# Two token tiles dense through all experts, six tiles sorted by expert through DRAM: a fused attention and top-2 expert layer on one core

## The chip, the core and the metric

The kernel runs on one core of one Trainium2 chip. The metric is the device time of one execution, in microseconds. The kernel before was timed in three runs, and one further execution was taken by the hardware profiler; the views quoted below come from that one. Engines are named as in the profile: PE is TensorE (PEld its weight loads), DVE is VectorE, ACT is ScalarE, POOL is GpSimd, SP is SyncE, which here only issues transfers.

## The reference

Input x has 1024 tokens of 512 columns. The layer is two residual blocks:

```python
x = x + attention(layernorm(x))
x = x + experts(layernorm(x))
```

Attention has 32 heads of 128 columns with decaying linear attention, a gate and an output projection. The expert block has 8 experts, each a 512 by 512 matrix with a bias, and picks the top 2 of them for each token:

```python
logits = x @ W_gate + b_gate
_, top_idx = jax.lax.top_k(logits, TOP_K)
y_all = jax.nn.relu(jnp.einsum('bsd,edh->bseh', x, W_e) + b_e)
y = jnp.take_along_axis(y_all, top_idx[..., None], axis=2)
return y.mean(axis=2)
```

So only 2 of the 8 expert outputs of a token enter the result.

## The kernel before, in words

Tokens are worked in 8 tiles of 128. All large products keep single precision by splitting: a matrix is cut into a rounded high part (made by ACT) and a low part (the rest, made by DVE), and `three` (lines 736 to 740) adds three matmuls: high by low, high by high, low by high.

**Attention.** A phase per head: in phase g the engines project head g, attend for head g-1 and add the output projection of finished pairs of heads into `yacc`. Phases 0 to 3 are written out, phases 4 to 31 are a loop of two phases a turn, phases 32 and 33 drain. While a phase runs, SP loads the next weights into `raw`, ACT and DVE split them into `wh` and `wl`.

**Between attention and experts.** PE makes the last pair's output projection in 8 `out_tile` steps (six matmuls each) into four banks `ps_out`. ACT and POOL scale the earlier sum `yacc` by the norm factor `rs` and add it to `xs`; DVE adds the last pair (`x2`, line 665), takes mean and variance, and ACT writes the normalised tile into `yacc`. PE turns it (`transpose_x`, four 128 by 128 transposes), ACT and DVE split it into `xh` and `xl`. Gate logits for half of the tokens at once are 12 matmuls (`logits`), turned back by `turn_logits`; `choose` on DVE ranks the 8 logits of each token and writes `route`, which is 0.5 for the two chosen experts and 0 for the others.

**Experts.** The order is expert by expert, tile by tile: 8 times 8 jobs. A job is 12 matmuls of 512 columns into one of the four banks (`expert_tile`); DVE adds the bias (`add_bias`, line 694), ACT takes relu times `route` (`weigh`, line 485), POOL adds the result to `xs` (line 343). SP loads expert e+2 into `raw` when expert e is split. After the last expert SP writes each tile of `xs` out.

Each engine works its own list of instructions in the order written; a semaphore wait holds up all that stands behind it on that engine. DMAs are all issued by SP; POOL issues none.

Of the kernel before, what the change touches and what calls it, by code (L numbers as in the profile page):

```python
# [9 lines left out]
F32R = mybir.dt.float32r  # L27
ACT = mybir.ActivationFunctionType
AX_X = mybir.AxisListType.X

P = 128
# [16 lines left out]
LAST = HEADS + 2  # L48
FIRST = 4

# [31 lines left out]
def layer(nc, x, weights, experts, head_consts, w_gate, b_gate, b_exp, tri, out):  # L82
    with ExitStack() as ctx:
        def sb(name, shape, dt=F32):
            return ctx.enter_context(nc.sbuf_tensor(name, shape, dt))

# [5 lines left out]


        xs = sb("xs", [P, TILES, HID])
        yacc = sb("yacc", [P, TILES, HID])
        xh = sb("xh", [P, HC, TOKENS], F32R)
        xl = sb("xl", [P, HC, TOKENS], F32R)
        raw = [sb(f"raw{j}", [P, HC, WCOLS]) for j in range(2)]
        wh = [sb(f"wh{j}", [P, HC, WCOLS], F32R) for j in range(2)]
        wl = [sb(f"wl{j}", [P, HC, WCOLS], F32R) for j in range(2)]  # L100
        qT = [sb(f"qT{j}", [P, TOKENS]) for j in range(2)]
        kT = [sb(f"kT{j}", [P, TOKENS]) for j in range(2)]
        gT = [sb(f"gT{j}", [P, TOKENS]) for j in range(2)]
        qdT = [sb(f"qdT{j}", [P, TOKENS]) for j in range(2)]
        v = sb("v", [P, TILES, 2 * HD])
        cst = [sb(f"cst{j}", [P, CCOLS]) for j in range(2)]
        kn_sb = sb("kn", [P, HD])
        pm_sb = sb("pm", [P, P])
        kv = [sb(f"kv{j}", [P, HD]) for j in range(2)]
        sq = [sb(f"sq{j}", [P, HALF]) for j in range(2)]  # L110
        gt = [sb(f"gt{j}", [P, HALF]) for j in range(2)]
        gh = [sb(f"gh{j}", [P, TOKENS], F32R) for j in range(2)]
        gl = [sb(f"gl{j}", [P, TOKENS], F32R) for j in range(2)]
        sqacc = sb("sqacc", [P, TOKENS])
        ident = sb("ident", [P, P])
        ones = sb("ones", [P, 2])
# [9 lines left out]
        wgh = sb("wgh", [P, HC, P], F32R)  # L126
        wgl = sb("wgl", [P, HC, P], F32R)
        bg = sb("bg", [EXPERTS, 1])
        tri_sb = sb("tri_sb", [P, EXPERTS, EXPERTS])
        lg = sb("lg", [P, TILES // 2, EXPERTS])  # L130
        more = sb("more", [P, TILES // 2, EXPERTS, EXPERTS])
        same = sb("same", [P, TILES // 2, EXPERTS, EXPERTS])
        rank = sb("rank", [P, TILES, EXPERTS])
        route = sb("route", [P, EXPERTS, TILES])

        bias = [v[:, 2 * j:2 * j + 2, :].rearrange("p a b -> p (a b)") for j in range(2)]
        z, relu = gt, sq
        wg = qT[0][:, 0:HC * P].rearrange("p (c n) -> p c n", c=HC)
        lgT = qT[1][0:EXPERTS, :]


# [6 lines left out]
        ps_out = [ps_vo, ps_proj[0], ps_proj[1], ps_kv]  # L148

# [5 lines left out]
        bias_in = [sem(f"bias_in{j}") for j in range(2)]  # L155
# [12 lines left out]
        wg_hi = sem("wg_hi")  # L168
        wg_lo = sem("wg_lo")
# [19 lines left out]
        y_scaled = sem("y_scaled")  # L189
        y_based = sem("y_based")  # L190
# [3 lines left out]
        logit_ready = sem("logit_ready")  # L194
        logit_turned = sem("logit_turned")
        rms_done = sem("rms_done")
        logit_done = sem("logit_done")
        routed = sem("routed")
        f_done = sem("f_done")
        z_ready = sem("z_ready")  # L200
        relu_ready = sem("relu_ready")
        f_added = sem("f_added")
        step = sem("step")

        block = ctx.enter_context(nc.Block())
        G1 = TILES // 2
        G2 = 2
        GROUPS = TILES // G2
        SCALED = 3
        SPLITS = HC * (LAST // 2)  # L210

        def expert_splits(e):

            return SPLITS + HC * (e // 2 + e % 2)

# [811 lines left out]
```

## Time and profile before

| | us |
|---|---|
| median of 3 runs | 1378.31 |
| the three runs | 1378.35, 1378.31, 1376.97 |
| span of the profiled execution, first to last instruction | 1375.4 |
| PE busy in it | 1340.6 |

For the profiled execution the profile gives the span alone; the median of the runs stands 2.9 us above it. Most of the span is the head loop, up to about 1152 us; the steps between attention and experts and the first expert take up to about 1220 us, the other seven experts the rest.

### The profile page before, as it was taken

What the parts mean: (1) busy time and instruction counts of PE and PEld (TensorE: products, weight loads), DVE (VectorE), ACT (ScalarE), POOL (GpSimd) and SP (SyncE); (2) the same over time, 40 slices, a digit from 0 to 9 for tenths busy, and PEclk for the clock granted to TensorE, in tenths of its full rate; (3) what the DMA queues carried; (4) which work ended last, traced back from release to release, by engine and by line L of the source; (5) the groups of instructions that cost most, each with busy time, mean ns of one, the idle gap of its engine ahead of it and who ended that gap; (6) DMA issues with size and microseconds to landing.
All of it is one profiled execution on the core that took longest, in us unless ns stands there. A gap on an engine that the chain in (4) does not pass through costs nothing.

```text
span 1375.4 us, 21522 instructions
## 1 busy us (share of the span) xinstructions
PE 1340.6 (97%) x7664; PEld 1161.8 (84%) x7664; DVE 521.5 (38%) x1078; ACT 479.9 (35%) x972; POOL 293.2 (21%) x218
## 2 busy tenths in 40 slices
PE   5999999999999999999999999999999997899998
PEld 4898888888888888888889898989898986678886
DVE  6233333333333333434343424243433336743332
ACT  3333333333333333333333333323333334433332
POOL 3111111111111111111111111111111113344444
PEclk9999999999999999999999999999999999999999
DMA  4111111111111111110101111111111112012111
GB/s 185 39 43 43 43 42 42 42 42 42 42 42 42 42 42 42 41 34 26 35 33 42 42 42 42 42 42 42 42 42 42 42 42 85 0 39 77 40 45 62
DMA packets 16988, 63.11 MB, mean 46 GB/s; under 512 B 1728, under 2 KB 5824, under 8 KB 12608
## 3 DMA queue, kind: packets, MB, share of 16 engines
q1 hardware_dynamic: 16960, 62.74, 13.0%
q8 instruction: 17, 0.28, 0.1%
q14 instruction: 11, 0.09, 0.0%
HBM read 60.64 MB, written 2.10 MB: 46 GB/s over the span
## 4 chain that ended last, share of the span: by engine, by line
PE 82%; issue 8%; POOL 7%; DVE 1%; ACT 0%; DMA 0%; POOLq 0%; SPq 0%; ACTq 0%; DVEq 0%
PE ps_proj L738 13%; PE ps_proj L740 13%; PE ps_proj L739 13%; PE ps_vo L738 9%; PE ps_vo L739 9%; PE ps_vo L740 9%; POOL xs L343 6%; PE ps_o L816 4%; PE ps_s L768 4%; PE ps_o L821 4%; PE ps_kv L811 3%; PE ps_t L766 2%; POOL xs L334 1%; POOL yacc L331 1%; DMA xs<-x 0%
## 5 line engine op out<-in xcount | busy, mean ns | idle before, releaser
L738 PE MATMUL ps_proj<-xl,wh 128*128 128x512 f32 x768 | 324.5, 423 | 1.9 <-DVE xl L558 1.9
L740 PE MATMUL ps_proj<-xh,wl 128*128 128x512 f32 x768 | 302.4, 394 | 0.0
L739 PE MATMUL ps_proj<-xh,wh 128*128 128x512 f32 x768 | 300.1, 391 | 0.0
L389 ACT ACTIVATE kn<-ps_t,cst 128x128 f32<-128x128 f32 x252 | 92.8, 368 | 516.8 <-PE ps_t L766 516.7
L601 DVE TENSOR_TENSOR pm<-ps_s,cst 128x128 f32<-128x128 f32 x252 | 73.4, 291 | 374.3 <-PE ps_s L768 374.3
L298 POOL TENSOR_TENSOR sqacc<-sqacc,sq 128x512 f32<-128x512 f32 x64 | 82.7, 1293 | 537.0 <-ACT sq L373 537.0
L310 POOL TENSOR_TENSOR qdT<-qT,cst 128x512 f32<-128x512 f32 x64 | 97.5, 1524 | 404.1 <-ACT qT L421 216.9
L738 PE MATMUL ps_vo<-wl,xh 128*128 128x256 f32 (+1 forms) x576 | 181.0, 314 | 2.5 <-DVE wl L563 2.5
L740 PEld LDWEIGHTS ps_proj<-xh,wl 128*128 128x128 f32 x768 | 144.5, 188 | 34.2
L740 PE MATMUL ps_vo<-wh,xl 128*128 128x256 f32 (+1 forms) x576 | 171.2, 297 | 0.0
L739 PE MATMUL ps_vo<-wh,xh 128*128 128x256 f32 (+1 forms) x576 | 170.7, 296 | 0.0
L738 PEld LDWEIGHTS ps_proj<-xl,wh 128*128 128x128 f32 x768 | 145.6, 190 | 24.0 <-DVE xl L558 2.8
L739 PEld LDWEIGHTS ps_proj<-xh,wh 128*128 128x128 f32 x768 | 145.8, 190 | 22.7
L619 DVE SCALAR_TENSOR_TENSOR kv<-kv,cst,ps_kv 128x128 f32<-128x128 f32 x192 | 66.7, 347 | 222.0 <-PE ps_kv L811 222.0
L563 DVE TENSOR_TENSOR wl<-raw,wh 128x640 fp32r<-128x640 f32 (+1 forms) x160 | 129.4, 809 | 14.5 <-ACT wh L362 14.5
L362 ACT ACTIVATE wh<-raw 128x640 fp32r<-128x640 f32 (+1 forms) x164 | 117.2, 716 | 0.0
L738 PEld LDWEIGHTS ps_vo<-wl,xh 128*128 128x128 f32 x576 | 110.5, 192 | 6.0 <-DVE wl L563 2.9
L739 PEld LDWEIGHTS ps_vo<-wh,xh 128*128 128x128 f32 x576 | 110.8, 192 | 3.0
L740 PEld LDWEIGHTS ps_vo<-wh,xl 128*128 128x128 f32 x576 | 110.2, 191 | 2.8
L738 PE MATMUL ps_vo<-wl,gh 128*128 128x512 f32 x244 | 107.1, 439 | 1.9 <-DVE xs L665 1.9
L343 POOL TENSOR_TENSOR xs<-xs,sq 128x512 f32<-128x512 f32 x64 | 83.9, 1315 | 110.6 <-ACT sq L485 110.6
L816 PE MATMUL ps_o<-pm,v 128*128 128x128 f32 x504 | 97.6, 275 | 1.2 <-DVE pm L601 1.2
(120 smaller groups left out, 2045.0 us busy)
## 6 DMA issues: line engine op xcount, KB each, us to landing
raw<-weights SPq DMA_DIRECT2D x34, 1280.0 KB, 5.8
raw<-experts SPq DMA_DIRECT2D x7, 1024.0 KB, 6.7
cst<-head_consts SPq DMA_DIRECT2D x32, 129.5 KB, 2.1
xs<-x SPq DMA_DIRECT2D x8, 256.0 KB, 5.6
v<-b_exp SPq DMA_DIRECT2D x8, 256.0 KB, 3.5
out<-xs SPq DMA_DIRECT2D x8, 256.0 KB, 2.0
qT<-w_gate SPq DMA_DIRECT2D x1, 256.0 KB
tri_sb<-tri SPq DMA_DIRECT2D x1, 32.0 KB
```

Source lines behind the costliest of these rows:

```text
L298: nc.gpsimd.tensor_tensor(sqacc[:, cols], sqacc[:, cols], sq[k][:, :], ALU.add).then_inc(sq_added, 1)
L310: nc.gpsimd.tensor_tensor(qdT[j][:, cols].rearrange("p (c i) -> p c i", i=P), qT[j][:, cols].rearrange("p (c i) -> p c i", i=P), cst[j][:, ...
L343: nc.gpsimd.tensor_tensor(xs[:, t, :], xs[:, t, :], relu[n % 2][:, :], ALU.add).then_inc(f_added, 1)
L362: nc.scalar.activation(wh[j][:, c, 0:cols], raw[j][:, c, 0:cols], ACT.Copy).then_inc(w_hi[j], 1)
L389: nc.scalar.activation(kn[:, :], pst[:, 0:HD], ACT.Copy, scale=cst[prev][:, KD:KD + 1]).then_inc(kn_ready, 1)
L563: nc.vector.tensor_tensor(wl[j][:, c, 0:cols], raw[j][:, c, 0:cols], wh[j][:, c, 0:cols].bitcast(F32), ALU.subtract).then_inc(w_lo[j], 1)
L601: nc.vector.tensor_tensor(pm[:, :], pss[:, 0:P], cst[prev][:, MASK:MASK + P], ALU.mult).then_inc(pm_ready, 1)
L619: nc.vector.scalar_tensor_tensor(kv[(s + 1) % 2][:, :], kv[s % 2][:, :], cst[prev][:, BD:BD + 1], ps_kv[:, 0:HD], ALU.mult, ALU.add).then_ ...
L738: nc.tensor.matmul(ps, stat[0], mov[1], start=first, stop=False)
L739: nc.tensor.matmul(ps, stat[0], mov[0], start=False, stop=False)
L740: return nc.tensor.matmul(ps, stat[1], mov[0], start=False, stop=last)
L816: last = nc.tensor.matmul(o, vs, pm[:, :], start=True, stop=s == 0)
```

## The change

The expert block is rebuilt. Tiles 0 and 1 go through all 8 experts as before (16 jobs, `dense_job`). For tiles 2 to 7 the kernel finds the row at which each token stands in the region of each of its two experts (`choose`, `places`, `place`), and POOL scatters the normalised rows there, by indices, into a DRAM buffer `sorted_rows` (12 indirect DMAs). Then 19 blocks of 128 sorted rows are worked, each with one expert: one block for every expert at a fixed place, and 11 blocks whose row and expert come from a table that DVE computes (`table`), read by SP and PE into registers. SP loads a block, PE turns it, ACT and DVE split it, PE makes the 12 matmuls, DVE adds the bias, ACT halves and takes relu, and SP writes the block back over its rows. When all 19 are back, POOL gathers each token's two rows (12 indirect DMAs), and DVE adds them to `xs`. The number of blocks does not depend on the data.

Around this: the loop of heads ends two phases earlier and phases 30 and 31 are written out; in each looped phase SP also clears 384 rows of `sorted_rows` by a copy of zeros (26 copies of 768 KB); all experts are loaded to places of their own, over the attention buffers that come free, and the low part is made in the place of the load; POOL makes the low part of three experts; the earlier sum is no longer added to `xs` by POOL, but the last pair is added into `yacc` (`add_last`) and `x2` reads it there; logits are made tile by tile (four matmuls of 8 columns).

The diff, its core:

```diff
 FIRST = 4
+PEELED = HEADS - 2
+REGION = TOKENS
+DENSE = 2
+SPARSE = TILES - DENSE
+JOBS = DENSE * EXPERTS
+BLOCKS = TOP_K * SPARSE + EXPERTS - 1
+FIXED = EXPERTS
+MOVED = BLOCKS - FIXED
+BLANK = 3
...
+                        row = g.times(BLANK * P, -FIRST * BLANK * P)
+                        sp.dma_start(sorted_rows[bass.ds(row, BLANK * P), :], blank).then_inc(blanked, 16)
...
+            def load_expert(i):
+
+                if i in (1, 2):
+                    sp.wait_ge(proj_done, BANKS * HEADS)
+                elif i in (3, 4):
+                    sp.wait_ge(o_done, 2 * HEADS)
+                    sp.wait_ge(gt_ready, 2 * HEADS)
+                else:
+                    sp.wait_ge(y_done, TILES * HEADS // 2)
+                sp.dma_start(er[:, WALK[i], :, :], experts[WALK[i]]).then_inc(ex_in[i], 16)
...
+            def load_block(b):
+
+                j = b % 3
+                if b >= FIXED:
+                    rows[b] = sp.value_load(row_of[0:1, b - FIXED:b - FIXED + 1], min_val=0, max_val=ROWS - P)
+                    e = sp.value_load(expert_of[0:1, b - FIXED:b - FIXED + 1], min_val=0, max_val=EXPERTS - 1)
+                else:
+                    rows[b], e = WALK[b] * REGION, WALK[b]
+                if b >= 3:
+                    sp.wait_ge(bt_done, b - 2)
+                sp.dma_start(xblk[j][:, :], sorted_rows[bass.ds(rows[b], P), :]).then_inc(xblk_in[j], 16)
+                load_bias(EXPERTS + b, e)
...
+            def store_block(b):
+
+                n = JOBS + b
+                sp.wait_ge(relu_ready, n + 1)
+                sp.dma_start(sorted_rows[bass.ds(rows[b], P), :], y[n % 4]).then_inc(y_sent[n % 4], 16)
...
+            sp.wait_ge(scattered, 16 * TOP_K * SPARSE)
+            for b in range(3):
+                load_block(b)
+            for b in range(BLOCKS):
+                if b == FIXED - 3:
+                    sp.wait_ge(table_ready, 2)
+                if b + 3 < BLOCKS:
+                    load_block(b + 3)
+                store_block(b)
+                if b == 3:
+                    for t in range(DENSE):
+                        sp.wait_ge(f_added, JOBS - DENSE + t + 1)
+                        sp.dma_start(out[t * P:(t + 1) * P, :], xs[:, t, :]).then_inc(out_sent, 16)
...
+            def expert_lo(i):
+
+                for c in range(HC):
+                    pool.wait_ge(ex_hi, HC * i + c + 1)
+                    nc.gpsimd.tensor_tensor(el[:, WALK[i], c, :], er[:, WALK[i], c, :],
+                                            eh[:, WALK[i], c, :].bitcast(F32), ALU.subtract).then_inc(ex_lo_pool, 1)
...
+                need(pool, f_added, n - DENSE + 1)
+                nc.gpsimd.tensor_tensor(xs[:, t, :], xs[:, t, :], y[n % 4], ALU.add).then_inc(f_added, 1)
...
+            def scatter(m):
+
+                pool.wait_ge(idx_ready, m)
+                for t in range(m * G2, (m + 1) * G2):
+                    for k in range(TOP_K):
+                        nc.gpsimd.indirect_dma_start(
+                            sorted_rows[:, :], bass.IndirectOffsetOnAxis(ap=idx[:, t, k:k + 1], axis=0),
+                            yacc[:, t, :], None).then_inc(scattered, 16)
+
+            expert_lo(2)
+            add_expert(0)
+            add_expert(1)
+            expert_lo(4)
+            add_expert(2)
+            add_expert(3)
+            pool.wait_ge(blanked, 16 * (PEELED - FIRST))
+            scatter(1)
+            add_expert(4)
+            add_expert(5)
+            expert_lo(6)
+            add_expert(6)
+            add_expert(7)
+            scatter(2)
+            for n in range(8, 11):
+                add_expert(n)
+            scatter(3)
+            for n in range(11, JOBS):
+                add_expert(n)
+
+            for j in range(4):
+                pool.wait_ge(y_sent[j], 16 * len([b for b in range(BLOCKS) if (JOBS + b) % 4 == j]))
+            for t in range(DENSE, TILES):
+                for k in range(TOP_K):
+                    nc.gpsimd.indirect_dma_start(landed[:, TOP_K * (t - DENSE) + k, :], None, sorted_rows[:, :],
+                                                 bass.IndirectOffsetOnAxis(ap=idx[:, t, k:k + 1], axis=0),
+                                                 ).then_inc(gathered[t], 16)
...
+            split_expert(1)
+            roots(slice(0, TILES), 3)
+            split_expert(2)
+            x2_norm(0)
+            for t in range(DENSE):
+                tile_hi(t)
+            for t in range(DENSE):
+                turned(t)
+            split_expert(3)
+            x2_norm(1)
+            weigh(0)
+            turned(2)
+            turned(3)
+            split_expert(4)
+            for n in range(1, 4):
+                weigh(n)
+            x2_norm(2)
+            split_expert(5)
+            turned(4)
+            turned(5)
+            for n in range(4, 8):
+                weigh(n)
+            x2_norm(3)
+            split_expert(6)
+            turned(6)
+            turned(7)
+            weigh(8)
+            split_expert(7)
+            for n in range(9, JOBS - 2):
+                weigh(n)
+            block_hi(0)
+            weigh(JOBS - 2)
+            block_hi(1)
+            weigh(JOBS - 1)
+            for b in range(BLOCKS):
...
+            def place(m):
+
+                tiles = slice(m * G2, (m + 1) * G2)
+                dve.wait_ge(place_done, m)
+                at_slot = ps_r[m % 2][:, PLACE:PLACE + G2 * EXPERTS]
+                link(nc.vector.tensor_tensor(slot[:, :, :], at_slot.rearrange("p (a b) -> p a b", a=G2),
+                                             sel[:, tiles, :], ALU.mult))
+                link(nc.vector.tensor_reduce(total[:, :], slot[:, :, :], AX_X, ALU.add))
+                link(nc.vector.tensor_reduce(idx[:, tiles, 1], slot[:, :, :], AX_X, ALU.max))
...
+            split_expert(1)
+            add_last(0)
+            add_last(1)
...
+            link(nc.vector.tensor_scalar(rs[:, :], rs[:, :], 0.5, None, ALU.mult))
+            moments(0)
+            add_last(2)
+            normalised(0)
+            for t in range(3, 6):
+                add_last(t)
+            for t in range(DENSE):
+                tile_lo(t)
+            moments(1)
             choose(0)
...
+            normalised(1)
+            add_bias(0)
+            add_bias(1)
+            add_last(6)
+            add_last(7)
+            split_expert(3)
+            add_bias(2)
+            add_bias(3)
+            moments(2)
             choose(1)
...
+            normalised(2)
+            place(1)
+            for n in range(4, 8):
+                add_bias(n)
+            moments(3)
+            choose(2)
+            normalised(3)
+            place(2)
+            split_expert(5)
+            for n in range(8, 11):
+                add_bias(n)
+            choose(3)
+            add_bias(11)
+            place(3)
+            split_expert(7)
+            add_bias(12)
+            add_bias(13)
+            table()
+            block_lo(0)
+            add_bias(14)
+            block_lo(1)
+            add_bias(15)
+            for b in range(BLOCKS):
+                if b + 2 < BLOCKS:
+                    block_lo(b + 2)
+                add_bias(JOBS + b)
+
+            for t in range(DENSE, TILES):
+                dve.wait_ge(gathered[t], 16 * TOP_K)
+                for k in range(TOP_K):
+                    nc.vector.tensor_tensor(xs[:, t, :], xs[:, t, :], landed[:, TOP_K * (t - DENSE) + k, :],
+                                            ALU.add).then_inc(combined, 1)
+                    if k + 1 < TOP_K:
+                        dve.wait_ge(combined, 2 * (t - DENSE) + k + 1)
...
+            def products(n, k, e):
+
+                for c in range(HC):
+                    last = three(ps_out[n % 4][:, :], (bh[k][:, c, :], bl[k][:, c, :]),
+                                 (eh[:, bass.ds(e, 1), c, :], el[:, bass.ds(e, 1), c, :]), c == 0, c == HC - 1)
+                last.then_inc(f_done, 1)
+
+            def dense_job(n):
+
+                i, t = n // DENSE, n % DENSE
+                if i == 0:
+                    pe.wait_ge(bl_ready, t + 1)
+                if t == 0:
+                    wait_lo(pe, i)
                 if n < 4:
...
+                    pe.wait_ge(y_added, TILES * (HEADS // 2 - 1) + n + 5)
                 else:
                     pe.wait_ge(z_ready, n - 3)
...
+            def turn_block(b):
+
+                pe.wait_ge(xblk_in[b % 3], 16 * (b // 3 + 1))
+                if b >= 2:
+                    pe.wait_ge(bl_ready, DENSE + b - 1)
+                else:
+                    pe.wait_ge(xT_ready, TILES - 1 + b)
                 for c in range(HC):
...
+                    last = nc.tensor.transpose(ps_o[b % 2][:, c * P:(c + 1) * P],
+                                               xblk[b % 3][:, c * P:(c + 1) * P], ident[:, :])
+                last.then_inc(bt_done, 1)
+
+            def expert_block(b):
+
+                e = WALK[b] if b < FIXED else pe.value_load(expert_of[0:1, b - FIXED:b - FIXED + 1],
+                                                            min_val=0, max_val=EXPERTS - 1)
+                pe.wait_ge(bl_ready, DENSE + b + 1)
+                pe.wait_ge(z_ready, JOBS + b - 3)
+                products(JOBS + b, 2 + b % 2, e)
 
             for t in range(2):
                 transpose_x(TILES + t)
             out_tile(TILES - 1)
...
+            dense_job(0)
+            logits(0)
+            logits(1)
+            for n in range(1, 4):
+                dense_job(n)
+            transpose_x(TILES + 2)
+            transpose_x(TILES + 3)
+            dense_job(4)
+            logits(2)
+            logits(3)
+            dense_job(5)
+            dense_job(6)
+            places(1)
             transpose_x(TILES + 4)
...
             transpose_x(TILES + 5)
...
+            dense_job(7)
+            logits(4)
+            logits(5)
+            dense_job(8)
+            dense_job(9)
+            places(2)
             transpose_x(TILES + 6)
...
             transpose_x(TILES + 7)
...
+            dense_job(10)
+            logits(6)
+            logits(7)
+            dense_job(11)
+            dense_job(12)
+            places(3)
+            for n in range(13, JOBS - 1):
+                dense_job(n)
+            turn_block(0)
+            dense_job(JOBS - 1)
+            turn_block(1)
+            for b in range(BLOCKS):
+                if b == FIXED:
+                    pe.wait_ge(table_ready, 2)
+                expert_block(b)
+                if b + 2 < BLOCKS:
+                    turn_block(b + 2)
 
 
```

## Rows read from the trace of the kernel before

**Rows 1.** The page: span and busy shares of the engines.
```profile
span 1375.4 us, 21522 instructions
...
PE 1340.6 (97%) x7664; PEld 1161.8 (84%) x7664; DVE 521.5 (38%) x1078; ACT 479.9 (35%) x972; POOL 293.2 (21%) x218
```

**Rows 2.** Windows: from:to, length, busy (x count) by engine, granted clock, DMA share, GB/s.
```profile
155.00:225.00 70.00, 70.00 (x417) 61.29 (x417) 25.56 (x54) 24.25 (x52) 11.29 (x8) 1.00 0.11 39
1152.50:1178.40 25.90, 17.45 (x81) 13.30 (x81) 18.98 (x42) 10.12 (x17) 19.09 (x14) 0.93 0.30 102
1178.40:1220.00 41.60, 37.29 (x160) 29.21 (x159) 25.02 (x55) 15.80 (x27) 10.84 (x8) 0.92 0.02 5
1217.00:1219.00 2.00, 2.00 (x7) 1.54 (x6) 0.59 (x1) 1.16 (x3) 2.00 (x2) 0.50 0.10 37
```

**Rows 3.** Timeline of PE: start, length, instruction, [idle before, releaser].
```profile
1155.43 1.84 PE L890 MATMUL ps_t<-ones,sqacc 128*128 128x2 f32 x16
...
1183.09 0.66 PE L748 MATMUL ps_o<-ident,yacc 128*128 128x128 f32 x4
1183.50 0.48 PE L738 MATMUL ps_proj<-wl,xh 128*128 128x512 f32 x1
...
1186.70 0.48 PE L738 MATMUL ps_s<-xl,wgh 128*128 128x512 f32 x1
...
1189.35 0.40 PE L740 MATMUL ps_s<-xh,wgl 128*128 128x512 f32 x1
...
1198.55 0.39 PE L738 MATMUL ps_vo<-wl,xh 128*128 128x512 f32 x1
...
1201.27 0.39 PE L738 MATMUL ps_proj<-wl,xh 128*128 128x512 f32 x1
```

**Rows 4.** Timeline of PE: waits between the attention and the experts.
```profile
1168.43 0.79 PE L738 MATMUL ps_proj<-wl,gh 128*128 128x512 f32 x1 [3.06 <-DVE xs L665]
...
1215.49 0.50 PE L738 MATMUL ps_vo<-wl,xh 128*128 128x512 f32 x1 [2.47 <-DVE wl L563]
```

**Rows 5.** Groups by line and shape: count, busy us, mean ns, idle before.
```profile
L694 DVE TENSOR_TENSOR gt<-ps_proj,v 128x512 f32<-128x512 f32 x32 | 22.0, 691 | 50.1 <-PE ps_proj L740 49.3 <-ACT sq L485 0.9
...
L485 ACT ACTIVATE sq<-gt,route 128x512 f32<-128x512 f32 x64 | 46.2, 724 | 111.6 <-DVE gt L694 101.2 <-DVE route L683 9.2 <-POOL xs L343 1.2
...
L343 POOL TENSOR_TENSOR xs<-xs,sq 128x512 f32<-128x512 f32 x64 | 83.9, 1315 | 110.6 <-ACT sq L485 110.6
...
L331 POOL TENSOR_SCALAR yacc<-yacc,rs 128x512 f32<-128x512 f32 x5 | 7.8, 1566 | 0.0
```

**Rows 6.** Timeline of DVE: last gated pass, routing, splits beside POOL and alone.
```profile
1154.66 0.75 DVE L583 SCALAR_TENSOR_TENSOR gl<-gt,cst,gh 128x512 fp32r<-128x512 f32 x1 [0.79 <-ACT gh L379]
...
1196.79 0.43 DVE L677 TENSOR_TENSOR more<-lg 128x256 f32<-128x256 f32 x1
...
1200.76 1.23 DVE L563 TENSOR_TENSOR wl<-raw,wh 128x512 fp32r<-128x512 f32 x1
...
1220.79 0.68 DVE L563 TENSOR_TENSOR wl<-raw,wh 128x512 fp32r<-128x512 f32 x1
```

**Rows 7.** Timeline, the last microseconds on PE and POOL.
```profile
1369.34 0.39 PE L740 MATMUL ps_kv<-wh,xl 128*128 128x512 f32 x1
...
1371.29 1.26 POOL L343 TENSOR_TENSOR xs<-xs,sq 128x512 f32<-128x512 f32 x1 [1.43 <-ACT sq L485]
```

**Rows 8.** The page: DMA issues, count, size, median us from issue to landing.
```profile
v<-b_exp SPq DMA_DIRECT2D x8, 256.0 KB, 3.5
out<-xs SPq DMA_DIRECT2D x8, 256.0 KB, 2.0
```

**Rows 9.** Landing of x (line 230); issue and register steps of line 248.
```profile
DMA to landing us min/median/max: 2.6/3.5/4.1
...
L248 SPq DMA_DIRECT2D raw<-weights x32: 328/333/435, 19.7 to 1112.2; - x32
L248 SPq FUSED_REGOPS  x28: 46/46/46, 153.1 to 1112.1; - x28
```

More of the change, by code:

```diff
@@ L125, in layer @@
         negm = sb("negm", [P, TILES])
[L126 to L139, printed above, removed]
+        wg = sb("wg", [P, HC, EXPERTS])
+        bg = sb("bg", [P, EXPERTS])
+        rc = sb("rc", [P, RCOLS])
+        route = sb("route", [P, DENSE, EXPERTS])
+        lg = sb("lg", [P, 2, EXPERTS])
+        more = sb("more", [P, 2, EXPERTS, EXPERTS])
+        same = sb("same", [P, 2, EXPERTS, EXPERTS])
+        rank = sb("rank", [P, 2, EXPERTS])
+        sel = sb("sel", [P, TILES, EXPERTS])
+        cum = sb("cum", [P, TILES + 1, EXPERTS])
+        slot = sb("slot", [P, 2, EXPERTS])
+        total = sb("total", [P, 2])
+        idx = sb("idx", [P, TILES, TOP_K], U32)
+        over = sb("over", [1, EXPERTS])
+        upto = sb("upto", [1, EXPERTS])
+        grid = sb("grid", [1, 16, EXPERTS])
+        owner = sb("owner", [1, 16])
+        prior = sb("prior", [1, 16])
+        row_of = sb("row_of", [1, 16], I32)
+        expert_of = sb("expert_of", [1, 16], I32)
+        sorted_rows = nc.dram_tensor("sorted_rows", (ROWS, HID), F32, kind="Internal").ap()
+        z = gt
+        bias = [spare_bias[:, :], yacc[:, 0, :], yacc[:, 1, :]]
+        y = [sq[0][:, :], sq[1][:, :], spare_y[0][:, :], spare_y[1][:, :]]
         ps_proj = [psum(f"ps_proj{j}") for j in range(2)]
@@ L647, in _, with split_expert, add_last, x2 @@
                 phase(Phase(FIRST + 1, r))
-            for g in (HEADS, HEADS + 1):
+            for g in range(PEELED, HEADS + 2):
                 phase(Phase(g))
+            def split_expert(i):
+                for c in range(HC):
+                    expert_lo(i, c)
+            def add_last(t):
+                dve.wait_ge(y_done, TILES * (HEADS // 2 - 1) + t + 1)
+                nc.vector.tensor_tensor(yacc[:, t, :], yacc[:, t, :], ps_out[t % 4][:, :], ALU.add).then_inc(y_added, 1)
+            def x2(t):
+                dve.wait_ge(y_added, TILES * (HEADS // 2 - 1) + t + 1)
+                link(nc.vector.scalar_tensor_tensor(xs[:, t, :], yacc[:, t, :], rs[:, t:t + 1], xs[:, t, :],
+                                                    ALU.mult, ALU.add))
@@ L861, in _ @@
                 phase(Phase(FIRST + 1, r))
[L862 removed]
+            for g in range(PEELED, HEADS + 1):
+                phase(Phase(g))
             def out_tile(t):
                 if t == 0:
[L867 removed]
+                    pe.wait_ge(w_lo[1], SPLITS + HC)
                     pe.wait_ge(kv_ready, KVN * HEADS)
@@ new lines, in places @@
+            def places(m):
+                pe.wait_ge(sel_ready, m + 1)
+                if m == 1:
+                    pe.wait_ge(consts_made, 1)
+                if m == GROUPS - 1:
+                    nc.tensor.matmul(ps_r[m % 2][:, COUNT:COUNT + EXPERTS], ones[:, :], cum[:, TILES, :],
+                                     start=True, stop=True)
+                for t in range(m * G2, (m + 1) * G2):
+                    spot = ps_r[m % 2][:, PLACE + (t % G2) * EXPERTS:PLACE + (t % G2 + 1) * EXPERTS]
+                    nc.tensor.matmul(spot, before_me[:, :], sel[:, t, :], start=True, stop=False)
+                    last = nc.tensor.matmul(spot, ones[:, :], cum[:, t, :], start=False, stop=True)
+                last.then_inc(place_done, 1)
```

584 lines of the change are left out of this document (317 added, 267 removed).

## The prediction

> **What bounds the kernel now.** First the page: PE is busy 97% of a span of 1375.4 us, and no other engine reaches half of it [rows 1]. Next the same busy time cut by stage: in the loop of heads PE is busy for all of the stretch, at full clock; from 1152.5 to 1220 us it is busy for 54.7 of 67.5 us, so 12.8 are idle [rows 2]. Then PE's timeline: from one expert job to the next it is 2.72 us, 12 matmuls of 0.23 us, without a gap [rows 3]. So the expert stage lasts as many times 2.72 us as there are jobs, and the stretch ahead of it is set by waits of PE for DVE [rows 4]. Where jobs go away, time goes down by 2.72 us each, as long as the new steps do not become the chain.
>
> The sum is made against the profiled span. The median of the runs, 1378.3, stands 2.9 us above it, and I add that difference back.
>
> **What is removed and what PE gets instead.** Jobs: 64 before, 16 + 19 = 35 after, the same 12 matmuls each. 29 x 2.72 = 78.9 us less [rows 3]. That count is fixed in the code, whatever tokens choose which expert.
>
> PE adds the turning of 19 blocks. A turned tile takes 0.41 us between neighbours (1183.09 to 1183.50), so 7.8 [rows 3]. Gate logits were 2 x 2.8 us (1186.70 to a matmul's pace behind 1189.35); they become 32 matmuls with a few columns, for which the norm sums are the nearest row, 1.84 us for 8, 0.23 each: 7.4. The places are 13 such matmuls, 3.0 [rows 3]. Together PE gets 12.6 us back.
>
> **The loop of heads** I cost at nothing. The clearing copies are queued on SP behind the weight load of the same phase and far ahead of the next; PE has no idle time there, and DMA is busy 11% [rows 2]. If they did delay a weight load, PE would show it at a phase's start. The two phases written out hold the same instructions. Lighter splits in phase 32 may give tenths.
>
> **From the attention to job 0.** POOL's scaling and adding of the earlier sum goes; instead DVE adds the last pair into `yacc` and reads it again, and ahead of that splits expert 0 (four passes of 0.68) [rows 6]. On DVE: last gated pass to 1155.4 [rows 6], four splits and two adds to 1159.7, seven small steps of 0.2 to 1161.5, two tiles of sum and moments to 1166, where POOL splits an expert beside it: DVE passes with both inputs in SBUF took 1.23 instead of 0.68 beside POOL [rows 6]. Then `add_last(2)` and the normalising steps to 1168.4, ACT to 1170, transposes, `out_tile(7)` at half clock after a wait of over 4 us. Job 0 starts near 1173, against 1178.4 before, where the third of the windows begins [rows 2].
>
> **The 15 dense jobs up to the first block.** PE's own work is 15 x 2.72 = 40.8, logits 7.4, places 3.0, six turned tiles 2.5: 53.7 us. But for each of four pairs of tiles DVE must run a chain in which PE's next piece waits: sum and moments (about 4), `choose` at half of the width that took 0.43 a step, 2.4 [rows 6], the normalising steps 1.2, two ACT passes 1.5, and between them bias adds of 0.69 that wait for ACT (0.72 each) and splits [rows 5]. That is 11 to 14 us a round, against some 11 us of PE work placed between. I take 2 to 3 us a round, and 2.6 once more where job 10 waits for DVE's split of the sixth expert: 13 in all. Job 14 ends at 1239.7.
>
> **The scatter.** The trace has no DMA issued by POOL and no DMA by indices. Let c be POOL's time for one of them, 128 rows of 2 KB. Below, 0.33, which SP takes to issue a transfer [rows 9]; above, two POOL passes over such a tile, 2 x 1.31 = 2.6 [rows 5]. I take 1.57, the POOL pass that reads one number per partition beside a 128x512 tile, as this one reads an index [rows 5].
>
> In a sentence of its own: the Trainium skill, page "DMA: Bandwidth & Descriptors", section "Anatomy of one DMA — SWDGE (gpsimd) path", puts a POOL DMA at a fixed 2.0 us plus bytes over 436 GB/s, nearly all of it completion, with little time to generate descriptors; by it c would be near the low bound and the sum near 1326. No row here shows which.
>
> On POOL `expert_lo(6)` waits for ACT's split of that expert, which stands behind `x2_norm(3)`: start 1219.7, four passes 5.3, two adds 2.6, `scatter(2)` 4c = 6.3, three adds 3.9, `scatter(3)` 6.3: 1244.1. It lands 2.0 later [rows 8]; SP, which waits for all 12, then loads block 0, 2.6 [rows 9]: 1248.7. Everything of SP behind that wait (blocks, their biases, the outputs of tiles 0 and 1) has no earlier customer. PE stands at `turn_block(0)` for 9 us with job 15 queued behind, and its clock falls: after an idle of 2.47 us the matmuls that followed ran at a granted clock of 0.50, which is 1.2 instead of 2.4 GHz [rows 2, 4]. Job 15 then takes about 4.7. The first block starts at 1254.2.
>
> **The blocks.** 19 x 2.72 + 17 x 0.41 = 58.7. ACT and DVE have about 1.4 us of work per block, SP three transfers. SP loads three blocks ahead, a load lands in 2.6 to 3.5 [rows 8, 9]. For the 11 moved blocks SP reads two registers from SBUF and PE one. A register step on SP is 0.05 us [rows 9]; a transfer round trip is 2.0 [rows 8]. With 0.6 us or less per read SP keeps up, with 2 it would add 0.9 per block. I take 2 us in all, range 0 to 10. Blocks end at 1314.9.
>
> **The tail.** Before, from the last matmul's end (1369.73) bias, relu and add end at 1372.55, and the last output closes the span: 5.7 us [rows 1, 7]. After: bias and relu 1.56 [rows 7], the store 2.0 [rows 8], then POOL, which waited for all 19 stores, issues 12 gathers one behind the other: 12 x 1.57 = 18.8. Nothing covers them. The last lands 2.6 later [rows 9], two DVE adds 1.4, output 2.0, closing 0.8: 29.2, so 23.5 more than before.
>
> **The sum.** 1314.9 + 29.2 = 1344.1, that is 31.3 less than 1375.4. By terms: jobs -78.9, PE's new work +12.6, stalls, clock and the earlier start of job 0 +9.5, tail +23.5, registers +2. Predicted time 1378.3 - 31.3 = 1347.
>
> **Rivals.** (a) Cheap indirect DMAs: c = 0.33. The tail loses 14.9, the scatter chain about 6 (then DVE's `place(3)` near 1234 sets it): 1326. For it: nothing of the 256 KB passes through POOL. Against it: POOL's plain passes cost 1.3 to 1.6. Chance 0.27.
> (b) The blocks are set by SP and its loads, because register reads are slow or three transfers of 256 KB per block crowd: up to +10, 1357. For it: the bias load lands in 3.5, not 2.0 [rows 8]. Against it: three blocks of lead. Chance 0.13.
> (c) The other side: POOL needs over 3 us for an indirect DMA. Each further microsecond of c costs 12 in the tail and 8 ahead of the first block, so the gain is gone at c = 1.57 + 31.3/20 = 3.1; at c = 4 it is 1396. For it: POOL must build 128 rows from indices spread over 128 partitions, which no row prices. Against it: POOL's dearest pass over a tile takes 1.57 [rows 5]. Chance 0.09.
> (d) More stalls in the dense part than I count, the clock falling in each round: before, two falls between 1178.4 and 1220 took the mean clock to 0.92 of 41.6 us [rows 2], 1.6 us each; six would cost 10: 1357. Chance 0.13; my own case 0.38.
>
> That POOL's work waits for DVE has a rule too: the Trainium skill, page "SBUF — State Buffer", section "SBUF: two separate sides", says that POOL writes descriptors through the port that it shares with DVE, and that an instruction of the one holds the other off. By it `scatter(3)` beside DVE's `split_expert(7)` would be late by up to four passes; no row here shows a descriptor being written. It belongs to (d).
>
> **How the numbers follow.** The time is that of my own case, 1347. From (a) with a dense part 6 us better, 1320, to c = 2.6, which gives 1347 + 20.6 = 1368, I leave out (c) and the corners. What a measurement of this kernel can tell from no change is 0.2%, 2.8 us. Slower than that needs c over 3.2 or several bounds at once: 0.09. Same 0.02. Faster 0.89.
>
> **What will show it.** PE should have 35 groups of 12 matmuls, 2.72 apart where nothing waits, and one long wait at the turn of block 0, released by a load from `sorted_rows`. POOL's indirect DMAs, issue to issue, give c directly, in the tail 12 in a row. Between blocks 8 and 18 any idle time of PE prices the registers. Wrong would be: PE idle in the loop of heads, blocks more than 3.3 us apart, or gathers that take over 3 us each.

## The result

The changed kernel took 1363.40 us (median of 4 runs, 1361.37 to 1363.86) beside 1378.15 us for the kernel before on the same chip: ratio 0.9893, 95% interval 0.9879 to 0.9907. It is faster by 14.8 us, where 31 were forecast. The direction is the one forecast and the time lies in the stated range of 1320 to 1368 us; the gain is about half the size. The profiled execution spans 1359.6 us where 1344.1 was predicted, 15.5 more.

The page of the changed kernel, the lines that answer to [rows 1]:

```profile
span 1359.6 us, 21239 instructions
...
PE 1281.8 (94%) x7450; PEld 1112.2 (82%) x7450; DVE 530.7 (39%) x1113; ACT 463.5 (34%) x958; POOL 253.5 (19%) x194
```

PE lost 58.8 us of work and the span only 15.8, so new idle time took the difference. The windows of the changed kernel place it (columns as in [rows 2]): the loop of heads, jobs 0 to 14, the way to the first block, the 19 blocks, the tail.

```profile
100.00:1100.00 1000.00, 1000.00 (x5985) 878.95 (x5985) 360.21 (x761) 342.62 (x733) 158.31 (x112) 1.00 0.16 61
...
1174.04:1247.28 73.24, 60.95 (x295) 50.09 (x293) 51.26 (x121) 28.42 (x50) 37.89 (x31) 0.91 0.29 107
1247.28:1257.01 9.73, 5.00 (x21) 4.19 (x21) 5.54 (x6) 1.32 (x2) 5.08 (x5) 0.82 0.52 171
1257.01:1331.07 74.06, 64.75 (x299) 48.78 (x297) 23.88 (x37) 22.87 (x37) 1.48 (x2) 1.00 0.58 187
1331.07:1359.60 28.53, 0.00 (x0) 0.00 (x0) 9.00 (x13) 0.63 (x1) 12.27 (x12) 0.54 0.56 179
```

Against the prediction: the first block starts at 1257.0 (1254.2 predicted, +2.8); the blocks take 74.1 us (60.7 predicted, +13.4); the tail takes 28.5 (29.2 predicted, -0.7). These three make up the 15.5. The clock is full in the block stage, so it is not the clock: PE is idle there for 9.3 of 74.1 us, and the pieces that stand apart no longer overlap at their ends. The chain of waits shows one turn of the loop that makes them (start, length, what):

```profile
1296.19 0.48 PE ps_o L1269 x4
1296.69 0.61 ACT bh L655
...
1297.32 0.06 DVE bl L936
1297.38 0.54 issue
1297.93 0.69 DVE gt L946
...
1298.64 0.64 ACT sq L674
1299.30 0.36 SPq L365
...
1299.70 0.27 SPq L352
...
1300.26 0.68 SPq L353
...
1301.38 2.65 DMA xblk<-sorted_rows
```

Read it downwards: turn of block 11, its two splits (the 0.54 us called "issue" are the rest of DVE's split, a pass of 0.69), then the bias add (`gt`, L946) and the ReLU (`sq`, L674) of block 9, the store of block 9, SP's two register reads for block 13, and the load of block 13, which lands at 1304.03; the turn of block 13 begins at 1304.07. From the turn of block 11 (1296.03) to that of block 13 are 8.04 us, so 4.02 a block, in place of 3.13. No product stands in this loop. It closes because DVE and ACT are given the bias add and ReLU of block b behind the splits of block b+2, and SP is given the load of block b+4 behind the store of block b. The "three blocks of lead" of the prediction are there in the buffers and not in the queues.

Where PE waits for rows, its own register read shows up too. The timeline of PE, and the steps of the line that reads the expert (count, min/median/max ns):

```profile
1287.56 0.66 PE L1269 MATMUL ps_o<-ident,xblk 128*128 128x128 f32 x4 [0.42 <-DMA xblk<-sorted_rows]
1289.02 0.49 PE L1046 MATMUL ps_vo<-el,bh 128*128 x1 [0.81 <-issue]
```
```profile
L1275 PEldq TENSOR_LOAD <-expert_of x11: 298/703/870, 1287.6 to 1326.2; - x11
L1275 PEldq FUSED_REGOPS  x11: 151/151/168, 1288.5 to 1326.6; - x11
```

This left three theories. **Chain:** the order of the queues makes the loop above. **Reads:** the register reads, 0.87 us on PE and 1.25 on SP per moved block by the medians of their steps, are the price. **Crowding:** three transfers of 256 KB per block set the pace. I first took the loop of the chain to be one of three blocks with PE's products and its read in it. The expectations below are worked out from that, and the first two runs showed that this was the wrong loop; the loop of two blocks above was read off the chain afterwards.

### The profile page after: what moved, and what is told of

It reads as the page before. It is cut to its first block, busy times and chain, and to the rows that moved or that the text cites. A ratio compares the mean times of both kernels' runs of the same rounds, so it can differ in the third digit from the quotient of the medians.

```text
span 1359.6 us, 21239 instructions
## 1 busy us (share of the span) xinstructions
PE 1281.8 (94%) x7450; PEld 1112.2 (82%) x7450; DVE 530.7 (39%) x1113; ACT 463.5 (34%) x958; POOL 253.5 (19%) x194
## 4 chain that ended last, share of the span: by engine, by line
PE 87%; DVE 4%; DMA 3%; POOL 2%; issue 2%; ACT 1%; SPq 1%; POOLq 0%; DVEq 0%; ACTq 0%
PE ps_proj L1046 14%; PE ps_proj L1048 14%; PE ps_proj L1047 13%; PE ps_vo L1048 9%; PE ps_vo L1046 9%; PE ps_vo L1047 9%; PE ps_o L1129 4%; PE ps_s L1081 4%; PE ps_o L1134 4%; PE ps_kv L1124 4%; PE ps_t L1079 2%; DMA xblk<-sorted_rows 2%; POOL landed L492 1%; DVE xs L873 1%; PE ps_o L1269 1%
## 5 line engine op out<-in xcount | busy, mean ns | idle before, releaser
L1046 PE MATMUL ps_vo<-wl,xh 128*128 128x256 f32 x512 | 154.2, 301 | 0.0
L1048 PE MATMUL ps_vo<-wh,xl 128*128 128x256 f32 x512 | 145.2, 284 | 0.0
L1047 PE MATMUL ps_vo<-wh,xh 128*128 128x256 f32 x512 | 144.5, 282 | 0.0
L758 DVE TENSOR_TENSOR wl<-raw,wh 128x640 fp32r<-128x640 f32 (+1 forms) x128 | 103.1, 805 | 13.3 <-ACT wh L513 13.3
L1046 PEld LDWEIGHTS ps_vo<-wl,xh 128*128 128x128 f32 x512 | 97.8, 191 | 0.4
L1047 PEld LDWEIGHTS ps_vo<-wh,xh 128*128 128x128 f32 x512 | 97.7, 191 | 0.4
L1124 PEld LDWEIGHTS ps_kv<-v,kn 128*128 128x128 f32 x442 | 82.7, 188 | 18.6 <-ACT kT L551 1.0
L1081 PE MATMUL ps_s<-qT,kT 128*128 128x128 f32 x504 | 97.2, 275 | 0.0
L1048 PEld LDWEIGHTS ps_vo<-wh,xl 128*128 128x128 f32 x512 | 97.2, 190 | 0.0
```

The source lines that it names most:

```text
L758: nc.vector.tensor_tensor(wl[j][:, c, cols], raw[j][:, c, cols], wh[j][:, c, cols].bitcast(F32), ALU.subtract).then_inc(w_lo[j], 1)
L1046: nc.tensor.matmul(ps, stat[0], mov[1], start=first, stop=False)
L1047: nc.tensor.matmul(ps, stat[0], mov[0], start=False, stop=False)
L1048: return nc.tensor.matmul(ps, stat[1], mov[0], start=False, stop=last)
L1081: nc.tensor.matmul(pss[:, 0:P], kT[prev][:, cols], qT[prev][:, cols], start=True, stop=True).then_inc(s_done, 1)
L1124: nc.tensor.matmul(ps_kv[:, 0:HD], kn[:, :], vs, start=True, stop=True).then_inc(kv_done, 1)
```

## The experiments

Each ratio is to the kernel before, timed on the same chip as the run; that of the changed kernel is 0.9893, and "by the ratios" means the difference of two ratios times 1377.5 us. Two lengths are given of each run's one profiled execution. The "stage" goes from the turn of block 1 to the end of the last matmul; it is 74.4 us in the changed kernel. The "pace" is the mean time from one turn to the next over turns 9 to 18, in which the moved blocks are worked; it is 4.11 us there.

**TensorE's expert as a constant.**

```diff
-                e = WALK[b] if b < FIXED else pe.value_load(expert_of[...], ...)
+                e = WALK[b % EXPERTS]
```

> Left out: TensorE takes the experts of the 11 moved blocks as constants, so that they are not the ones the table names; SP still reads row and expert from registers. Chain theory (block b+4's rows are asked for only behind store b on SP, store b waits for a bias add and a ReLU that stand behind the next block's split, and TensorE's register read of 0.87 us lies in the same round of three blocks): a round is 3.3 + 0.36 + 1.25 + 0.35 + 2.8 + 0.41 + 0.8 + 2.72 = 12.0 us for three moved blocks; without the read 11.2, so 0.27 less per block, about 3 us in all, and the rest of TensorE's idle time goes to waiting for rows. Rival, reads alone (each register read on TensorE is paid in full): 11 x 0.87 = 9.6 us less. Rival, crowded transfers (the three 256 KB transfers of a block set its period): no change.

Measured: 1362.29 us, ratio 0.9894 [0.9877, 0.9910], that of the changed kernel. The stage is 75.3 us, the pace 4.23. The gaps marked "issue" are gone, and PE's waits for rows between 1255.5 and 1318 went from 4.0 to 9.0 us. A read of 0.87 us per block was taken out and nothing came of it: "reads alone" falls for PE, and so does my loop of three blocks, which had this read in it. The loop of two blocks, read off the chain above, has no read of PE in it and so allows for no change. So did crowding; the later runs tell these two apart.

**Rows and experts as constants on SP too.**

```diff
-                    rows[b] = sp.value_load(row_of[...], ...)
-                    e = sp.value_load(expert_of[...], ...)
+                    rows[b], e = WALK[b % EXPERTS] * REGION + P * (b // EXPERTS), WALK[b % EXPERTS]
```

> Left out: TensorE and SP both take the moved blocks' experts and rows as constants (other rows of the same kind, the same work). Chain theory: a round of three moved blocks is 12.0 - 0.8 - 1.25 = 9.9 us, 3.3 per block, about 8 us less in all; the fixed blocks stay as they are (about 3.5 to 3.7 each, with waits for rows left). Reads alone: 13 us less, every block at 3.13 us. Crowded transfers: under 2 us less.

Measured: 1360.27 us, ratio 0.9879 [0.9863, 0.9896]: some 2 us less than the changed kernel by the ratios, whose intervals overlap, where 8 were expected of the chain and 13 of the reads alone. The stage is 72.7 us, the pace 3.92. No register is read in the stage at all, and it is still some 12 us longer than forecast. SP's reads with their steps are in the loop (1.7 us of the 8.04, from 1299.66, the end of the store's issue, to 1301.38; in this run 0.04). But the loads, now issued closer behind stores and biases, took 4.1 us to land in the median in place of 2.7, which gave most of it back. So crowding is real as a reaction; the loop decides.

**Bias add and ReLU ahead of the next split.** On both engines the two lines of the block loop change places:

```diff
-                if b + 2 < BLOCKS:
-                    block_lo(b + 2)
                 add_bias(JOBS + b)
+                if b + 2 < BLOCKS:
+                    block_lo(b + 2)
```

> In the block loop VectorE's bias add and ScalarE's ReLU of block b stand ahead of the split of block b+2. Chain theory: store b leaves SP 1.9 us earlier, so rows of block b+4 are asked for 1.9 us earlier; the fixed blocks come to 3.13 us each (about 3 us less in all), the moved ones to what TensorE itself needs with its read, 2.72 + 0.41 + 0.8 = 3.93 (about 2 us less): 4 to 5 us less, waits for rows near zero. Reads alone or crowded transfers: no change in the moved blocks.

Measured: 1353.50 us, ratio 0.9828 [0.9812, 0.9845], 9 us less than the changed kernel by the ratios, twice what I expected. The stage is 66.1 us, the pace 3.56. All reads and all bytes are still there. Most of the excess has a place in the timeline: the gap behind the turns of moved blocks, which I had put at 0.8 each, is now 0.46 at the most, and behind six of the ten turns there is next to none. The timeline of PE (turn of block 9, ahead of the first moved block) and the reads of PE's sequencer, the part of PE that takes its instructions in order, show why:

```profile
1284.90 0.60 PE L1269 MATMUL ps_o<-ident,xblk 128*128 128x128 f32 x4
```
```profile
L1275 PEldq TENSOR_LOAD <-expert_of x11: 302/553/682, 1283.2 to 1317.9; - x11
```

The first read began at 1283.2, 1.7 us before the turn that stands ahead of it in PE's order; in the changed kernel it began at 1287.6, with that turn (1287.56). When rows are there early, the sequencer reads the register while products are still queued.

**The load ahead of the store.** Only SP's order is changed.

```diff
-                if b + 3 < BLOCKS:
-                    load_block(b + 3)
+                if b + 4 < BLOCKS:
+                    load_rows(b + 4)
+                if b + 3 < BLOCKS:
+                    load_bias(EXPERTS + b + 3, heads[b + 3])
                 store_block(b)
```

> SP asks for the rows of block b+4 ahead of bias b+3 and store b, so that they no longer stand behind the store; nothing else is moved. Chain theory: the same as with the bias add first, 4 to 5 us less, waits for rows near zero, moved blocks at about 3.93 us. Crowded transfers: the rows are asked for earlier but land later, under 1 us less. Reads alone: no change in the moved blocks.

Measured: 1350.25 us, ratio 0.9800 [0.9784, 0.9817], 13 us less than the changed kernel by the ratios, where 4 to 5 were expected. The stage is 64.1 us, the pace 3.36. Loads landed later (3.9 us in the median, 2.7 before), and PE waited for rows only 1.6 us in the stage. The same loop is opened at another link, with the bias add still behind the split: two ways to open one loop, each enough for most of the gain.

**Biases of 2 KB in place of 256 KB.**

```diff
+                if k < EXPERTS: ...
+                else:
+                    sp.dma_start(bias[k % 3][0:1, :], b_exp[bass.ds(e, 1), :])...
```

> Left out: the biases of the 19 sorted blocks arrive on one partition only (2 KB in place of 256 KB, same issue, same place in SP's queue); the rest of the order is that of the changed kernel. Crowded transfers: a third of the bytes is gone, blocks come to 3.2 us each, 10 us or more less than the changed kernel. Chain theory (the run with the load ahead of the store took 13 us off with the same bytes, so order counts, not bytes): each round of three blocks holds one landing of rows, which may shrink from 2.8 to 3.5 us to some 2.2; 19/3 x 0.7 = about 4 us less at the most, and TensorE goes on waiting for rows.

Measured: 1359.90 us, ratio 0.9872 [0.9857, 0.9887], some 3 us less than the changed kernel by the ratios, whose intervals overlap. The stage is 72.8 us; the pace of the moved blocks stayed at 4.15, and the gain lies in the fixed ones (turns 1 to 9 took 28.6 us in place of 30.9). With a third of the bytes gone the moved blocks are as slow as before, so crowding is not what sets them. The rows landed in 2.7 us in the median in both kernels.

**Both orders.** The edits of the two runs above, together.

> Bias add and ReLU ahead of the next split, and rows asked for ahead of the store. With the load ahead alone TensorE waits for rows only 1.6 us in the whole stage, so the chain theory expects nothing more: within 1 us of that run (about 1350 us). If the stores' lateness still cost something by itself (blocks of y held longer, transfers bunched), up to 2 us less.

Measured: 1347.51 us (5 runs, 1347.13 to 1347.93), ratio 0.9782 [0.9769, 0.9795]: 30 us less than before, the size that was forecast. It beats both kernels. Against the load ahead alone it is 2.5 us less by the ratios, whose intervals overlap, where at most 2 were expected. In the profiles the stage is shorter, 62.0 us against 64.1, and the pace is 3.21; nearly all of this lies in turns 8 to 11, which took 9.7 us in place of 11.9. Its windows, of blocks and tail (the first begins at the second product of block 0; from the first product, 1256.10, the blocks take 61.6 us):

```profile
1256.41:1317.72 61.31, 60.18 (x296) 49.03 (x294) 25.48 (x37) 21.03 (x37) 1.29 (x1) 1.00 0.70 226
1317.72:1345.60 27.88, 0.00 (x0) 0.00 (x0) 8.99 (x13) 0.63 (x1) 12.71 (x12) 0.55 0.60 183
```

The timeline of PE around a moved block in it, and its register read:

```profile
1285.68 0.40 PE L1054 MATMUL ps_vo<-eh,bl 128*128 x1
1285.91 0.60 PE L1275 MATMUL ps_o<-ident,xblk 128*128 128x128 f32 x4
1286.38 0.49 PE L1052 MATMUL ps_proj<-el,bh 128*128 x1
...
1289.24 0.60 PE L1275 MATMUL ps_o<-ident,xblk 128*128 128x128 f32 x4
1289.60 0.48 PE L1052 MATMUL ps_proj<-el,bh 128*128 x1
```
```profile
L1281 PEldq TENSOR_LOAD <-expert_of x11: 300/308/541, 1281.8 to 1312.3; - x11
```

The same 11 reads are there, 308 ns in the median, and from turn to turn of the moved blocks it is 3.2 to 3.3 us. DMA is busier than in the changed kernel, 70% against 58%, and PE waits for rows only once in the stage, 1.13 us at the turn of block 3.

**Both orders, and no register reads.**

> The run with both orders changed, and in it the moved blocks' rows and experts as constants on SP and TensorE (left out: routing of the moved blocks by the table; same amount of work). If a register read on TensorE is hidden as long as products stand queued before it, and on SP as long as rows are asked for early: within 1 us of the run with both orders. Reads alone: 7 us or more less than it (11 reads of 0.87 us on TensorE).

Measured: 1348.04 us, ratio 0.9781 [0.9768, 0.9794], with a stage of 61.9 us. With the loop open the reads cost nothing that can be measured; with the loop in place, taking them out gave some 2 us.

**Dense job 15 ahead of the first turn.** Added to both orders:

```diff
-            for n in range(13, JOBS - 1):
+            for n in range(13, JOBS):
                 dense_job(n)
             turn_block(0)
-            dense_job(JOBS - 1)
             turn_block(1)
```

> The run with both orders changed, and in it dense job 15 ahead of the turn of block 0, on every engine. In the changed kernel TensorE stands 4.7 us before that turn, waiting for the rows that the last four scatters and the first load bring (landed at 1252.0), and does job 15 (3.5 to 4 us at the lower granted clock) only behind it. With job 15 done in that wait the first product of block 0 comes 0.4 + 0.4 + 0.6 + 0.7 = 2.1 us after the turn begins, at about 1254.5 in place of 1257: 2 us less than the run with both orders. If the landing is not what ends the wait, or moves back with it: no change.

Measured: 1347.38 us, ratio 0.9776 [0.9763, 0.9790], no difference from both orders. PE now waits twice, and the second wait takes the place of the job that used to fill it:

```profile
1251.66 1.11 PE L1273 MATMUL ps_o<-ident,xblk 128*128 128x128 f32 x4 [2.08 <-DMA xblk<-sorted_rows]
1254.85 1.11 PE L1273 MATMUL ps_o<-ident,xblk 128*128 128x128 f32 x4 [2.08 <-DMA xblk<-sorted_rows]
```

The rows of block 1 were issued at 1249.78, 0.85 us behind those of block 0 with bias 0 between them, and landed 3.2 us behind. The first product of block 0 started at 1255.62, where 1254.5 was expected; the 1256.2 of the next expectation is the start of its second product.

**Rows 0 to 2 alone.** The biases of blocks 0 and 1 go ahead of SP's wait for the scatters.

> The run with both orders changed and dense job 15 ahead of the turn of block 0, and in it the biases of blocks 0 and 1 asked for ahead of SP's wait for the scatters, so that rows 0, 1 and 2 go out first and alone. In the run with job 15 first the gain was lost because rows 1, asked for behind bias 0, landed at 1254.85, 3 us behind rows 0. If crowding of the first loads is what held them: rows 1 land before turn 0 is done, the first product of block 0 starts at about 1253.7 in place of 1256.2, and the whole is 2 to 2.5 us less than with both orders. If the first landings are late for another cause (the scatters' own writes): no change.

Measured: 1345.99 us, ratio 0.9774 [0.9761, 0.9788]. The second wait is gone (both turns run together at 1252.60), and the first product starts at 1254.67, 0.95 us earlier than in the run before; 1253.7 was expected. Rows 0 went out 0.93 us later than there (1249.86 for 1248.93), though the last scatter began at the same time within 0.04 us; why is not shown. Of the 2 to 2.5 us expected the median shows 1.5 against another chip's runs, the ratios 1.1, and the intervals overlap: the landing is shown, the gain in time is not resolved. In the profiles the scatters of different runs come at times up to 2.7 us apart (last scatter at 1244.29 with both orders, 1247.00 with six gathers), which covers differences of this size.

**Six gathers in place of twelve**, on both orders.

```diff
-                for k in range(TOP_K):
+                for k in range(1):
                     nc.gpsimd.indirect_dma_start(landed[...], None, sorted_rows[:, :], ...)
```

> The run with both orders changed, with 6 gathers at the end in place of 12 (left out: the gather of each row's second expert; the first one's rows are added twice). If POOL's issue sets the tail, at 0.96 us busy and 0.30 us to the next: 6 x 1.26 = 7.6 us less than with both orders. If the landing of the gathered rows sets it (the last add begins 3.5 us behind the last gather's end), clearly less than 7.6, some 4 to 5 us.

Measured: 1341.16 us, ratio 0.9733 [0.9718, 0.9748]. From the last matmul to the end of the span it is 20.9 us against 27.9: 7.0 less in the profiles (6.7 by the ratios of the timed runs), of the 7.6 that issue alone would give. So most of the tail is set by POOL's issue; six fewer gathers free 8.2 us on POOL, and the last landing, 4.8 us behind the last gather's end in place of 3.5, takes 1.3 back.

## Why the prediction was wrong, step by step

**The step that failed** is "The blocks": "SP loads three blocks ahead", with 58.7 us of PE's work and "2 us in all" for the registers. It measured 74.1 us. The two terms of PE's work were right: with both orders changed 19 blocks took 61.6 us, reads included. What was missing is the wait: SP's load of block b+4 stands behind the store of block b, that store behind a bias add and a ReLU which stand behind the splits of block b+2, and those behind the turn of block b+2, which needs its own load. All of it stood in the code and could have been followed there; I counted buffers and engine time ("ACT and DVE have about 1.4 us of work per block"), not what stands in front of the issuing instruction in its queue.

**Rival (b)** named the right place and the wrong reasons. Slow reads or crowded transfers were put at up to +10; reads taken out of PE gave nothing, reads taken out of both engines 2 us, a third of the bytes 3 us (these two not clear of noise), and either change of order 9 to 13. One of the prediction's signs would have misread the trace: idle time of PE between blocks 8 and 18 did not price the registers, since as much of it stayed when PE's read was gone.

**The loop of heads at nothing: right.** PE is busy for all of 100 to 1100.

**Job 0 near 1173: right**, 1174.04. **The dense part: half right.** Predicted were 13 us of stalls up to job 14. The timeline of PE shows them, five on DVE and ACT and 1.18 at job 14 (1244.24):

```profile
1183.68 0.47 PE L1046 MATMUL ps_proj<-el,bh 128*128 128x512 f32 x1 [2.16 <-DVE yacc L868]
1204.61 0.59 PE L1237 MATMUL ps_t<-sel,before_me 128*128 128x8 f32 x2 [4.31 <-DVE cum L913]
1221.58 0.39 PE L1237 MATMUL ps_s<-sel,before_me 128*128 128x8 f32 x2 [2.00 <-DVE cum L913]
1223.49 1.79 PE L1061 MATMUL ps_o<-ident,yacc 128*128 128x128 f32 x8 [0.85 <-ACT yacc L631]
1226.99 0.79 PE L1046 MATMUL ps_proj<-el,bh 128*128 128x512 f32 x1 [1.71 <-DVE el L766]
```

Together 12.2 us. But PE's work took 61.0 us there where I had 53.7, at a mean granted clock of 0.91: behind two of the waits jobs took 4.2 and 4.9 us, at granted clocks of 0.70 and 0.58. That is the falling clock of rival (d), without more waits than I had counted. Job 14 ended at 1247.3 and not at 1239.7. The wait of 9 us that I had put behind it took up most of this and became 4.73; the first block started 2.8 us late, since the rows of block 0 landed at 1252.0 and not at 1248.7, and job 15 took 3.9 us in place of 4.7.

**The scatter and c.** c was taken as 1.57, between 0.33 and 2.6. The timeline of POOL, from the low part of the seventh expert to the last scatter, and two of the gathers:

```profile
1224.74 5.82 POOL L449 TENSOR_TENSOR el<-er,eh 128x512 fp32r<-128x512 f32 x4 [8.96 <-ACT eh L524]
...
1240.46 1.29 POOL L457 TENSOR_TENSOR xs<-xs,y 128x512 f32<-128x512 f32 x1
1242.06 1.19 POOL L464 DMA_INDIRECT sorted_rows<-yacc,idx  x1 [0.31 <-DVE idx L925]
1243.55 1.48 POOL L464 DMA_INDIRECT sorted_rows<-yacc,idx  x1 [0.30 <-issue]
...
1346.00 0.95 POOL L492 DMA_INDIRECT landed<-sorted_rows,idx  x1 [0.30 <-issue]
1347.26 0.95 POOL L492 DMA_INDIRECT landed<-sorted_rows,idx  x1 [0.30 <-issue]
```

From one start to the next it is 1.26 us, nearer to my value than to rival (a)'s 0.33; rivals (a) and (c) fall. The Trainium skill, page "DMA: Bandwidth & Descriptors", section "Anatomy of one DMA — SWDGE (gpsimd) path", gives little time to the making of descriptors; the measured 0.95 us on POOL and 0.30 to the next one differ from that, and the measurement decides. `scatter(3)` began at 1242.06 and not at 1237.8 because two chains were late together: its indices, behind PE's late job 12, were written at 1241.79, and POOL was through its adds at 1241.75, having begun `expert_lo(6)` at 1224.74 in place of 1219.7. Which of the two would have been later alone is not shown.

**The tail: right in sum, by luck: its errors cancel.** 12 gathers from 1335.48 to 1351.11 are 15.6 us in place of 18.8. From the last store's issue to the first gather it was 2.9 us in place of 2.0 (the store itself landed in 2.0), and the last add began 4.6 us behind the last gather in place of 2.6. That the kernel with both orders changed takes the 1347 us of the forecast is in part luck too: its first block starts 1.9 us late, its blocks take 0.9 more, and its tail is 1.3 shorter.

## What to carry to other kernels

A buffer count is not a lead. Before costing a load as hidden, follow what stands ahead of its issue in that engine's queue, and what stands ahead of that on the other engines: if the path comes back to an earlier load of the same loop, its length divided by the blocks in it is the pace, whatever the busy shares say. Work that only feeds a store, placed ahead of work that feeds the next block, may cost nothing and open such a loop; and a load whose buffer is free belongs ahead of a store that waits. When a wait and a small step (a register read) stand side by side, take the wait away before pricing the step: it may only be bare because nothing was queued ahead of it.

## What the runs showed of the hardware

A pass on DVE over 1x16 elements took 3.81 us, where the steps of the same chain around it took 0.16 to 0.28. Timelines of DVE and of POOL beside it:

```profile
1247.51 3.81 DVE L969 SCALAR_TENSOR_TENSOR prior<-prior,rc 1x16 f32<-1x16 f32 x1
```
```profile
1247.59 1.27 POOL L457 TENSOR_TENSOR xs<-xs,y 128x512 f32<-128x512 f32 x1
1248.81 2.47 POOL L457 TENSOR_TENSOR xs<-xs,sq 128x512 f32<-128x512 f32 x2
```

It ends at 1251.32, with POOL's three adds (1251.28), and took 3.80 to 3.86 us in the ten other runs of the new expert block. The Trainium skill, page "SBUF — State Buffer", section "SBUF: two separate sides", has an instruction of the one engine hold the other off at their common port; these rows agree that DVE's pass was held off, though for three instructions of POOL and not for one. It was not on the path here.

POOL's DMA instructions were lengthened too. Timelines of DVE and of POOL around the two longest scatters and one gather:

```profile
1241.70 2.48 DVE L766 TENSOR_TENSOR el<-er,eh 128x512 fp32r<-128x512 f32 x4
1340.36 1.42 DVE L1036 TENSOR_TENSOR xs<-xs,landed 128x512 f32<-128x512 f32 x2 [8.51 <-DMA landed<-sorted_rows,idx]
```
```profile
1340.55 1.32 POOL L492 DMA_INDIRECT landed<-sorted_rows,idx  x1 [0.30 <-issue]
```

The scatters at 1242.06 and 1243.55, beside DVE's split of an expert, took 1.19 and 1.48 us in place of 0.96; the gathers at 1340.55 and 1348.51, beside DVE's adds, took 1.32 and 1.35. In all eleven runs every scatter or gather over 1.05 us ran beside a DVE pass over 128x512 elements, and every one without any DVE pass beside it took 0.94 to 0.99. Not every one beside such a pass was longer. That agrees with the rule on which the prediction drew, in direction and not in size: the first two scatters of `scatter(3)` took 0.75 us more between them, not up to four passes.

A register read from SBUF cost PE's sequencer 703 ns in the median in the changed kernel and 308 ns with both orders; on SP the first of two reads took 271 ns and the second 687. Why the same read takes twice as long in one place is not settled.
